# A GNN layer with routed FFN: the first twelve groups gathered from the raw features, and one tile in 32 groups fetched row by row by SyncE

## What was changed

- The first 12 groups (`RAW`) are gathered from the raw features `x` instead of the normalized table; these gathers wait for their row numbers and no longer for the stored table. VectorE computes the moments of their tiles, and ScalarE normalizes them in the ring, in three batches of four groups: one ahead of the index work, one ahead of the main loop, one in the loop's first ticks.
- From group 47 on, each 32nd group (16 groups in all) has two gathers instead of three. Its third tile comes by 128 transfers of one row each from SyncE, each with a row number loaded into a register, into one of two buffers (`side`).
- The chunks of the features are normalized in the memory of weights and sums; the weights are loaded after the table is stored. ScalarE normalizes all seven tiles of a chunk and clears `sums`, where GpSimd did part of it. ScalarE issues the loads of the features, and in the loop the transfers of `normed_x` and `resid`, which SyncE issued; SyncE issues the loads of `dst` and `edge_type`, which GpSimd issued.
- GpSimd sets the lower bounds ahead of the cast of the row numbers and the upper ones behind it; ScalarE copies the first table of row numbers ahead of the first deviation.

```diff
@@ -57,6 +58,11 @@
     TURNS = (2, 3)
     LAG = 2
     AHEAD = 7
+    EVERY = 32
+    AFTER = 16
+    LOADED = 32
+    RAW = 12
+    RAW_BATCH = 4
     NG_FULL = E // GE
     NG = -(-E // GE)
     NGT = -(-NG // 8) * 8
...
+    def sided(g):
+
+        return g >= EVERY and (g - AFTER) % EVERY == EVERY - 1
+
+    def tiles(g):
+
+        return J - sided(g)
+
+    def tiles_through(g):
+
+        return sum(tiles(n) for n in range(g % RING, g + 1, RING))
+
+    SIDED = sum(sided(g) for g in range(NG))
...
-        chunk_rows = [ring_rows[:, c * CH:(c + 1) * CH, :] for c in range(NCH - 1)] + [closed_rows[:, 0:CH, :]]
+        def rows_of(a):
+            return a.rearrange("p k n -> p (k n)").rearrange("p (v d) -> p v d", d=D)
+        rel_rows, w1_rows, w2_rows, sums_rows = (rows_of(a[:, :, :]) for a in (rel_sb, w1_sb, w2_sb, sums))
+        chunk_rows = [rel_rows[:, 0:CH, :], rel_rows[:, CH:2 * CH, :], w1_rows[:, 0:CH, :], w2_rows[:, 0:CH, :],
+                      sums_rows[:, 0:CH, :], sums_rows[:, CH:2 * CH, :], closed_rows[:, 0:CH, :]]
+        residual_rows = [ring_rows[:, c * CH:(c + 1) * CH, :] for c in range(NCH - 1)] + [closed_rows[:, 0:CH, :]]
...
+        side_rows = sb("side_rows", [SIDED, P], I32)
+        side = sb("side", [P, 2, 2, HALF + GAP])
...
-            sp.dma_start(loop_sb[:, :, :], loop_w.rearrange("(k p) o -> p k o", p=P)).then_inc(loop_in, 16)
+
+            sp.wait_ge(pads_set, 3)
+            sp.wait_ge(x_in[2], 16)
+            for a, to in ((dst, dst_s), (edge_type, type_s)):
+                sp.dma_start(to[:, 0:full_tiles, :], a[0:full_tiles * P * GE].rearrange("(t p e) -> p t e", p=P, e=GE)).then_inc(edges_in, 16)
+                sp.dma_start(to[0:rest, full_tiles, :], a[full_tiles * P * GE:NG_FULL * GE].rearrange("(p e) -> p e", e=GE)).then_inc(edges_in, 16)
+                sp.dma_start(to[rest:rest + 1, full_tiles, 0:E - NG_FULL * GE],
+                             a[NG_FULL * GE:E].rearrange("(p e) -> p e", p=1)).then_inc(edges_in, 16)
+
+            side_span, side_from = EVERY * GE, AFTER * GE
+            sp.dma_start(side_rows[:, :], src[side_from:side_from + SIDED * side_span].rearrange("(q e) -> q e", e=side_span)[:, side_span - P:side_span]
+                         ).then_inc(side_rows_in, 16)
 
             def store(c):
 
                 sp.wait_ge(norm_ready, c + 1)
-                sp.wait_ge(norm_pool_ready, c + 1)
                 sp.dma_start(table_chunks[c], chunk_rows[c]).then_inc(stored, 16)
 
...
+            sp.wait_ge(stored, 16 * NCH)
             for k in range(KC):
                 sp.dma_start(rel_sb[:, k, :].rearrange("p (r o) -> p r o", r=R),
                              rel_w[:, k * P:(k + 1) * P, :].rearrange("r p o -> p r o")).then_inc(rel_in, 16)
             sp.dma_start(w1_sb[:, :, :], w1.rearrange("(k p) h -> p k h", p=P)).then_inc(ffn_w_in, 16)
+            sp.dma_start(loop_sb[:, :, :], loop_w.rearrange("(k p) o -> p k o", p=P)).then_inc(loop_in, 16)
             sp.dma_start(w2_sb[:, :, :], w2.rearrange("(m p) d -> p m d", p=P)).then_inc(ffn_w_in, 16)
 
-            def quad(of, q):
-                first, past = QUAD * q, min(QUAD * (q + 1), NB)
-                return of[first * P:past * P, :].rearrange("(b p) d -> p b d", p=P), past - first
-
-            def load_normed(q):
-                rows, n = quad(table, q)
-                sp.dma_start(normed_x[:, 0:n, :], rows).then_inc(normed_x_in, 16)
-
-            def keep_residual(q):
-                rows, n = quad(residual, q)
-                sp.wait_ge(resid_ready, min(QUAD * (q + 1), NB))
-                sp.dma_start(rows, resid[:, 0:n, :]).then_inc(resid_stored, 16)
-
-            sp.wait_ge(stored, 16 * NCH)
-            load_normed(0)
+            rows, n = quad(table, 0)
+            sp.dma_start(normed_x[:, 0:n, :], rows).then_inc(normed_x_in, 16)
             sp.wait_ge(tables_ready, 1)
...
-            for q in range(1, QUADS):
-                sp.wait_ge(loop_turned, QUAD * q)
-                load_normed(q)
-                keep_residual(q - 1)
-            keep_residual(QUADS - 1)
+            def side_tile(q):
+
+                for first in range(0, P, LOADED):
+                    registers = [sp.alloc_register(f"row{q * P + first + n}") for n in range(LOADED)]
+                    sp.load(registers, side_rows[q:q + 1, first:first + LOADED])
+                    rows = [sp.snap(register, donate=True, min_val=0, max_val=N - 1) for register in registers]
+                    for n in range(LOADED):
+                        sp.dma_start(side[first + n:first + n + 1, q % 2, :, 0:HALF],
+                                     table[bass.ds(rows[n], 1), :].rearrange("o (h d) -> o h d", h=2)).then_inc(side_in[q % 2], 16)
+
+            sp.wait_ge(side_rows_in, 16)
+            for q in range(SIDED):
+                if q > 1:
+                    sp.wait_ge(summed, EVERY * (q - 1) + AFTER)
+                side_tile(q)
 
             sp.wait_ge(summed, NG)
             sp.wait_ge(agg_ready, NB + 1)
             sp.wait_ge(resid_stored, 16 * QUADS)
             for c in range(NCH):
-                sp.dma_start(chunk_rows[c], residual_chunks[c]).then_inc(resid_in[c], 16)
+                sp.dma_start(residual_rows[c], residual_chunks[c]).then_inc(resid_in[c], 16)
...
-            pool.wait_ge(src_in, 16 * 3)
-            nc.gpsimd.tensor_copy(src_f, src_s).then_inc(src_f_ready, 1)
-
-            for c in range(NCH):
-                pool.wait_ge(norm_scaled, 2 * c + 2)
-                pool.sem_inc(pool_carrier, 1)
-                for v in range(ACT_TILES, CH):
-                    last = nc.gpsimd.tensor_scalar(chunk_rows[c][:, v, :], chunk_rows[c][:, v, :], chunk_rstd[:, c, v:v + 1],
-                                                   chunk_shift[:, c, v:v + 1], ALU.mult, ALU.add)
-                last.then_inc(norm_pool_ready, 1)
-            nc.gpsimd.memset(sums[:, :, :], 0.0).then_inc(sums_clear, 1)
-
-            pool.wait_ge(src_f_ready, 1)
-            for k, of, lag in ((0, lowest_block, 0), (1, highest_block, WAIT_CLEAR)):
+            pool.wait_ge(consts, CONSTS)
+            nc.gpsimd.memset(closed_rows[P - 32:P, 0:CH, :], 0.0).then_inc(node_pad_set, 1)
+
+            def bounds(k, of, lag):
+
                 for b in range(NB + 1):
                     first = closes[b - 1] + 1 + lag if b else 0
                     last = min(closes[b] + 1 + lag if b < NB else NG, NG)
                     if first < last:
                         nc.gpsimd.memset(of[:, first:last], float(b + k)).then_inc(bounds_set, 1)
 
+            pool.wait_ge(node_pad_set, 1)
+            bounds(0, lowest_block, 0)
+            pool.wait_ge(bounds_set, NB)
+            pool.wait_ge(src_in, 16 * 3)
+            nc.gpsimd.tensor_copy(src_f, src_s).then_inc(src_f_ready, 1)
+            pool.wait_ge(src_f_ready, 1)
+            bounds(1, highest_block, WAIT_CLEAR)
+
             last_row = pool.to_reg(NB * P - 1)
 
             def gather(g):
 
                 if g >= RING:
                     pool.wait_ge(summed, g - RING + 1)
-                for j in range(J):
-                    pool.indirect_dma_start(messages[0:EP, g % RING, j * D:(j + 1) * D], None, table,
+                if g == RAW:
+                    pool.wait_ge(stored, 16 * NCH)
+                if g % P == 0:
+                    pool.wait_ge(slab_taken, g // P + 1)
+                for j in range(tiles(g)):
+                    pool.indirect_dma_start(messages[0:EP, g % RING, j * D:(j + 1) * D], None, x if g < RAW else table,
                                             bass.IndirectOffsetOnAxis(ap=gather_rows[0:EP, g, j:j + 1], axis=0)).then_inc(gathered[g % RING], 16)
 
-            pool.wait_ge(stored, 16 * NCH)
-            pool.wait_ge(slab_taken, GT)
-            pool.sem_inc(pool_carrier, 1)
             for g in range(RING):
...
+            x_chunks = x[0:last_first * P, :].rearrange("(c p v) d -> c p v d", p=P, v=CH)
+            for c in range(NCH - 1):
+                act.dma_start(chunk_rows[c], x_chunks[c]).then_inc(x_in[c], 16)
+            act.wait_ge(node_pad_set, 1)
+            act.dma_start(closed_rows[0:last_whole, 0:CH, :],
+                          x[last_first * P:last_first * P + last_whole * CH, :].rearrange("(p v) d -> p v d", v=CH)).then_inc(x_last_in, 16)
+            act.dma_start(closed_rows[last_whole:last_whole + 1, 0:last_rest, :],
+                          x[N - last_rest:N, :].rearrange("(p v) d -> p v d", p=1)).then_inc(x_last_in, 16)
...
-                for v in range(ACT_TILES):
+                for v in range(CH):
...
+            def raw_deviate(k):
+
+                act.wait_ge(raw_step, 2 * J * RAW_BATCH * (k + 1))
+                tiles = slice(J * RAW_BATCH * k, J * RAW_BATCH * (k + 1))
+                nc.scalar.activation(raw_deviation[:, tiles], raw_moments[:, tiles, 1], ACT.Sqrt, bias=eps[:, 0:1]).then_inc(raw_deviated, 1)
+
+            def raw_norm(g):
+
```

(136 more changed lines are left out.)

## The computation

```python
def layernorm(x, eps=1e-05):
    m, v = mean(x, -1), var(x, -1)
    return (x - m) / sqrt(v + eps)

def gnn(edge_index, x, edge_type, weight, h_bias, loop_weight):
    src, dst = edge_index
    hx = einsum('ni,rio->rno', x, weight)
    agg = segment_sum(hx[edge_type, src], dst, num_segments=x.shape[0])
    return agg * 0.5 ** 0.5 + h_bias + (x @ loop_weight) * 0.5 ** 0.5

def ffn(x, wr, br, w1, b1, w2, b2):          # x is [1, 6250, 256]
    weights = (einsum('bsd,do->bso', x, wr) + br)[..., 0]
    k = max(1, int(0.5 * s))
    idx = top_k(weights, k)[1][:, :k - 1]
    h = gelu(x[idx] @ w1 + b1)
    y = (h @ w2 + b2) * weights[idx]
    return x + zeros_like(x).at[idx].set(y)

x = x + gnn(edge_index, layernorm(x), edge_type_8, weight, h_bias, loop_weight)
x = x + ffn(layernorm(x)[None], wr, br, w1, b1, w2, b2)[0]
```

## Where the time went without the edit

| what | value |
|---|---|
| time, median of 3 runs | 2165.26 us (2164.54 to 2166.77) |
| profiled execution, own time | 2165.49 us |
| its span | 2163.8 us |
| PE busy | 1731.9 us (80%) |
| GpSimd (POOL) busy | 1574.3 us (73%) |
| VectorE (DVE) busy | 775.9 us (36%) |
| ScalarE (ACT) busy | 692.3 us (32%) |
| chain that ended last | POOL 57%, issue 19%, PE 16%, DMA 4%, DVE 3%, ACT 1% |

### One profiled run, no edit

How to read it: one execution, slowest core, us unless ns; L and a number is a source line. 1 busy time by engine, 2 the same in 40 slices (tenths; PEclk the granted TensorE clock), 3 DMA queues, 4 the chain that set the end, 5 groups by cost and what they waited for, 6 DMA issues and landing times.

```text
span 2163.8 us, 24160 instructions
## 1 busy us (share of the span) xinstructions
PE 1731.9 (80%) x8696; PEld 1468.2 (68%) x8696; DVE 775.9 (36%) x1720; ACT 692.3 (32%) x1398; POOL 1574.3 (73%) x1765
## 2 busy tenths in 40 slices
PE   1588888778888888888887898887888888888883
PEld 0466677667776766767776677776776677776672
DVE  6433333332333333343243333333323333333336
ACT  3133233333323333333332332333333333233242
POOL 7777777777777777777777777777777777777730
PEclk9899999999999999999999999999999999999995
DMA  9833433433333333333333333433333343343326
GB/s 331 285 105 105 123 106 105 124 105 105 115 114 105 115 114 105 114 115 106 115 115 105 114 115 105 115 115 105 115 115 105 111 118 105 106 124 105 107 84 213
DMA packets 118226, 265.44 MB, mean 123 GB/s; under 512 B 28469, under 2 KB 64036, under 8 KB 118104
## 3 DMA queue, kind: packets, MB, share of 16 engines
q0 software_dynamic: 79024, 219.70, 35.0%
q1 hardware_dynamic: 39080, 44.17, 6.3%
HBM read 244.52 MB, written 19.25 MB: 122 GB/s over the span
## 4 chain that ended last, share of the span: by engine, by line
POOL 57%; issue 19%; PE 16%; DMA 4%; DVE 3%; ACT 1%; DVEq 0%; POOLq 0%; ACTq 0%
POOL messages L432 56%; PE bank L680 6%; PE bank L712 5%; DMA messages<-normed_table,gather_rows 4%; PE bank L743 3%; DVE acc L1122 1%; DVE hidden L798 1%; PE bank L714 1%; PE bank L733 1%; PE bank L690 1%; DMA messages<-in_x 0%; ACT closed L537 0%; ACT L566 0%; ACT hidden L566 0%; POOL acc L423 0%
## 5 line engine op out<-in xcount | busy, mean ns | idle before, releaser
L432 POOL DMA_INDIRECT messages<-normed_table,gather_rows x1614 | 1541.1, 955 | 492.2 <-issue 482.2
L680 PE MATMUL bank<-messages,onehot 128*128 128x256 f32 x3228 | 854.2, 403 | 335.1 <-DMA messages<-normed_table,gather_rows 328.9
L680 PEld LDWEIGHTS bank<-messages,onehot 128*128 128x128 f32 x3228 | 592.2, 197 | 455.5 <-DMA messages<-normed_table,gather_rows 383.7
L973 DVE SCALAR_TENSOR_TENSOR sums<-bank,regular,sums 128x256 f32 x538 | 260.2, 484 | 1288.6 <-PE bank L690 1277.4
L531 ACT ACTIVATE stage<-bank 128x256 f32<-128x256 f32 x538 | 206.6, 384 | 1381.2 <-PE bank L680 1380.7
L712 PE MATMUL bank<-rel_sb,closed 128*128 128x256 f32 x1568 | 354.7, 379 | 2.1 <-ACT closed L537 2.1
L712 PEld LDWEIGHTS bank<-rel_sb,closed 128*128 128x128 f32 x1568 | 297.7, 190 | 43.5 <-ACT closed L537 3.1
L892 DVE TENSOR_TENSOR onehot<-bank,keys 128x768 f32<-128x768 f32 x269 | 254.8, 948 | 0.1
L690 PE MATMUL bank<-ident,stage 128*128 128x128 f32 x1076 | 210.5, 278 | 0.3 <-DVE sums L973 0.3
L743 PE MATMUL bank<-w_sb,hidden 128*128 128x256 f32 x784 | 201.4, 414 | 3.0 <-ACT hidden L566 2.8
L733 PEld LDWEIGHTS bank<-normed_t,w_sb 128*128 128x128 f32 x1568 | 198.6, 205 | 4.5 <-ACT normed_t L558 0.7
(11 more groups left out here) (153 smaller groups left out, 533.0 us busy)
## 6 DMA issues: line engine op xcount, KB each, us to landing
messages<-normed_table,gather_rows POOLq DMA_INDIRECT x1614, 2.8
normed_x<-normed_table SPq DMA_DIRECT2D x12, 512.0 KB, 4.0
acc<-in_x SPq DMA_DIRECT2D x12, 512.0 KB
residual<-resid SPq DMA_DIRECT2D x12, 512.0 KB, 3.5
node_out<-acc SPq DMA_DIRECT2D x12, 512.0 KB
messages<-in_x POOLq DMA_DIRECT2D x6, 896.0 KB, 10.8
normed_table<-messages SPq DMA_DIRECT2D x6, 896.0 KB, 8.5
messages<-residual SPq DMA_DIRECT2D x6, 896.0 KB, 10.5
```

Source lines behind the costliest of these rows:

```text
L432: pool.indirect_dma_start(messages[0:EP, g % RING, j * D:(j + 1) * D], None, table, bass.IndirectOffsetOnAxis(ap=gather_rows[0:EP, g, j:j ...
L680: last = nc.tensor.matmul(banks[g % STAGES][:, 0:D], onehot[0:EP, g % SLOTS, j, :], messages[0:EP, slot, j * D:(j + 1) * D], start=(j == 0 ...
L973: V.scalar_tensor_tensor(sums[:, :, to], banks[TURNS[g % 2]][:, 0:D].rearrange("p (n m) -> p n m", m=W), regular[:, 0:1], sums[:, :, to], ...
```

## Expected

GpSimd's gathers were taken to bound the main loop. From 2165.3 us, 20 us came off for fewer gathers and 24 us for the earlier start, with 1 us given back: near 2122 us, range 2107 to 2145 us.

## On the chip

Faster: a run takes 1.8% less time than it did.

| | before | after |
|---|---|---|
| time, median | 2166.02 us (2164.54 to 2167.04, 4 runs) | 2127.57 us (2126.90 to 2128.47, 4 runs) |
| ratio, 95% interval | | 0.9823 (0.9806 to 0.9840) |
| profiled execution, own time / span | 2165.49 / 2163.8 us | 2126.90 / 2125.2 us |

A forecast was written before the change was run, and what follows sets the result against it.

The forecast's parts named there:

- A gather costs its own duration and its issue, 1.257 us, and 16 less save 20 us: Main loop: 16 groups lose one of three GpSimd gathers, each 955 ns plus about 0.30 us of issue; 20 us saved.
- The gathers start near 17 us: Kernel start: row numbers turned right after the cast, which ended at 14.8 us before, so gathers start near 17 us.
- The tables are ready near 72 us, since the index work stands behind ScalarE's chain: Start: index work of 24.7 us follows ScalarE's normalization, ending near 45 us, and the first raw batch's factors; tables near 72 us.
- The start gains 24 us, with the ring full and the 43rd gather at 76 us: Start: ring full near 70 us, first sum near 74 us, 43rd gather at 76 us instead of 100.8 us; 24 us gained.
- SyncE has time for the rows, 0.6 us each: Loop's single-row transfers: 128 rows take 77 us where 32 groups last 119 us; at 1.2 us a row, about 2650 us.
- ScalarE's issues in the loop give back 1 us: Main loop: transfers that ScalarE now issues may give back 1 us of the gain.

## Afterwards

### Why the prediction was right, and which of its steps missed

The changed kernel took 2127.6 us in place of 2166.0 us, where 2122 us (2107 to 2145 us) was forecast. **The main cause of the 38 us is that GpSimd's stream of gathers, which sets the pace of the kernel, has 16 fewer of them and starts earlier.** The last gather begins 38.9 us sooner in the profiles: 20.1 us by the 16 gathers that are gone, 14.4 us by the earlier start and 4.5 us by a slightly faster pace. The 16 gathers alone, put into the kernel before, made it 20.4 us faster (2146.3 us). With three gathers in every group again and the raw groups kept, the kernel took 2145.4 us, 21.3 us faster than the 2166.7 us before measured beside it. The parts, 20.4 and 21.3 us, come to somewhat more than the whole of 38.5 us; in the profile of the kernel with the raw groups and three gathers everywhere, the gathers led by 2.6 us more than in the changed kernel.

- **A gather costs its own duration and its issue, 1.257 us, and 16 less save 20 us: right.** Behind the start the gathers follow each other each 1.2549 us, so 16 are worth 20.1 us. That follows from the profile before: 482.2 of the 492.2 us that GpSimd was idle ahead of its gathers were "issue", and TensorE waited 328.9 us for the gathered rows. Put into the kernel before by themselves, the 16 gathers less made it 20.4 us faster, so they came off the end in full.
- **The gathers start near 17 us: missed by 7 us.** They started at 23.79 us. The row numbers' cast had needed no wait at 13.04 us in the kernel before, where GpSimd issued the features from 2.86 us on. Now ScalarE issues them from 0.90 us, and the cast waited 11.8 us. With six of the seven chunks of the features held back until the row numbers had landed, the cast waited 1.28 us and began at 8.12 us. The Trainium skill, "DMA: Bandwidth & Descriptors", section "Queues, rings and completion order", says that each DMA engine takes turns between the queues that have work for it; these two traces agree that row numbers in one queue are slowed by features in another. The miss went on into the next step: with three gathers in every group and the same start otherwise, the row numbers happened to land 2.7 us sooner, and the index work and the 43rd gather were 2.7 us sooner too. Holding the features back didn't mend it: the gathers began 9.5 us earlier, but the kernel took 2129.2 us.
- **The tables are ready near 72 us, since the index work stands behind ScalarE's chain: right order, missed by 5 us.** They were ready at 76.6 us. The index work took 22.8 us, from 53.83 us on. ScalarE's copy of the row numbers stands ahead of its first deviation, so the late row numbers held up the whole normalization, whose first tiles began at 25.67 us in place of 16.23 us. With the features held back, the last of them landed at 44.4 us and the index work began at 55.5 us all the same. In that kernel the transfers were the limit, with the DMA engines full from 10 to 40 us (share 1.03); in the changed kernel ScalarE's late chain was: the share was 0.88 in that stretch, and ScalarE was busy 19.5 of the 20 us from 30 to 50 us. The prediction had the chain's length nearly right (29 us forecast, 27.6 us measured) and its start almost 10 us too early; the index work took 1.9 us less than assumed.
- **The start gains 24 us, with the ring full and the 43rd gather at 76 us: this is the term that was too big.** It gained 14.4 us. The 43rd gather began at 81.28 us (19.6 us of lead), as the tables were late, and then came a stop of 5.9 us that the prediction did not have. VectorE takes the moments of the second raw batch behind the tables, ScalarE normalizes its 12 tiles until 90.5 us, and only then stages the first sum; TensorE has to turn the first sum ahead of its third group, so the ring stayed full. With that batch and the third not normalized, the stop was gone and the kernel took 2122.4 us, 5.2 us less, while the DMA engines were as busy as before. The forecast gave the second batch no price on the engines that carry out the first groups. So of the 10 us that the start fell short, some 5 us are the late tables and 5 us this stop.
- **SyncE has time for the rows, 0.6 us each: right in its conclusion, too low in its size.** All 2048 went from 100.46 to 1872.2 us with 72.7 us of waits, so one took (1771.7 - 72.7) / 2048 = 0.83 us, of which the issue instruction is 0.562 us. 128 rows are 106 us where 32 groups last 119 us. TensorE never waited for them, but one tile in 28 groups (104 us) would be past the limit, by this working; no run tried it.
- **ScalarE's issues in the loop give back 1 us: nothing of it shows.** The kernel before with the 16 gathers taken out and these issues on ScalarE gained 20.4 us where the gathers alone are worth 20.1 us.
- **Not foreseen: the gathers' pace rose by 0.2%,** the time from one gather to the next falling from 1.2579 to 1.2549 us, which is 4.5 us and made up for part of the miss above. That the total was off by 5.6 us only is luck to this extent. It came with the new start and layout and not with the side tiles: the mean gather lasted 951 ns with the first alone and 956 ns with the second alone. Behind the 96th gather, some 370 of 1500 gathers lasted 950 to 960 ns in the kernel before and in the one with the side tiles alone, and at most 19 in each of the four kernels with the new start; nearly all others lasted 940 to 950 ns in all six. So it belongs to the kernels and is not the spread of executions. Which part of the new start or layout does it stays open.

### What to carry to other kernels

Where one engine's stream of transfers sets the pace and hardly ever waits, count its issues: each one given to a queue that has time is worth its duration plus its issue, here 1.255 us, as long as no other engine is close to its own limit. A head start of such a stream can be worth less than it looks (here 21.5 us at the first gather and 14.4 us at the 97th), because a full ring turns the lead into a wait for the consumer; find the first consumer's own chain (here tables, normalization of the raw tiles, the first staging) and price the added work there. Look too at what else hangs on the data that the stream starts with: here the row numbers held up ScalarE's normalization as well as the gathers. Work that is only moved out of the way of a start, here the normalization of tiles already gathered, must not stand in an in-order engine ahead of the operation that frees the ring.

### What the runs showed of the hardware that was not expected

Gathers that GpSimd issued while VectorE carried out an instruction with two large inputs in SBUF took up to 2.6 times as long as their neighbours. In the changed kernel's timeline:

```profile
59.77 2.16 DVE L949 TENSOR_TENSOR acc<-acc,hidden 128x1920 f32<-128x1920 int32 x1
60.30 2.45 POOL L468 DMA_INDIRECT messages<-in_x,gather_rows  x1 [0.30 <-issue]
...
61.96 2.16 DVE L950 SCALAR_TENSOR_TENSOR acc<-acc 128x1920 f32<-128x1920 int32 x1
63.05 1.89 POOL L468 DMA_INDIRECT messages<-in_x,gather_rows  x1 [0.30 <-issue]
```

The two gathers took 2.45 and 1.89 us where their neighbours took 0.95 us. In the kernel before, the same two instructions stood at 46.15 and 48.34 us, and the gathers under them took 2.48 and 1.86 us, while the stretches differ in what was being loaded. With the features held back until the row numbers had landed, GpSimd had issued all its raw gathers before these two instructions (at 61.48 and 63.67 us), and its 36 raw gathers had a mean of 951 ns in place of 1027 ns. The Trainium skill, "SBUF — State Buffer", section "Who interferes with whom", says that a VectorE instruction with two SBUF inputs contends with a GpSimd instruction that reads SBUF; a gather reads its row numbers there, and the traces agree. In the changed kernel's main loop, too, 30 of the 47 gathers that overlapped VectorE's `x<-normed,wr_b`, with two inputs, took over 0.975 us. No run took these instructions away alone. The cost, 2.4 us, lay within the filling of the ring and not on the path to the 43rd gather.
